# Loading a layer group's weights one phase earlier, and row sums from a column of ones

**Profile.** One profiled execution on the slowest core, in us unless ns is written; L12 is line 12 of the kernel. 1 busy time (PEld: TensorE's weight loads), 2 busy tenths in 40 slices (PEclk: granted clock), 3 DMA queues, 4 the chain that ended last, 5 costly groups with the idle time before them and its releaser, 6 DMA issues. The chain is left out here.

```text
span 2350.2 us, 34546 instructions
## 1 busy us (share of the span) xinstructions
PE 1889.3 (80%) x13155; PEld 1381.3 (59%) x13155; DVE 1318.0 (56%) x2826; ACT 952.4 (41%) x2591; POOL 384.2 (16%) x387
## 2 busy tenths in 40 slices
PE   6888878788888594069899899999988888885990
PEld 2555566676666341064678775677866666664560
DVE  6788844444445547843755614745536488467345
ACT  2122234332324247411755523737516833861332
POOL 0244410000000001024530001420020012003005
PEclk9999979898999797589999999999999899898995
DMA  5000055050310100021000000000020100002334
GB/s 183 1 0 1 0 212 212 2 208 5 144 70 1 41 1 0 0 73 47 2 2 18 1 1 1 2 1 2 1 63 24 51 20 34 2 1 68 100 106 119
DMA packets 66717, 106.77 MB, mean 45 GB/s; under 512 B 13792, under 2 KB 48823, under 8 KB 66551
## 3 DMA queue, kind: packets, MB, share of 16 engines
q1 hardware_dynamic: 63194, 96.04, 12.1%
q0 software_dynamic: 3072, 8.39, 1.2%
q10 hardware_dynamic: 288, 0.13, 0.0%
HBM read 52.20 MB, written 52.35 MB: 44 GB/s over the span
## 5 line engine op out<-in xcount | busy, mean ns | idle before, releaser
L587 ACT ACTIVATE second_P<-banks,second_most 128x120 f32<-128x120 f32 (+2 forms) x512 | 193.3, 418 | 32.1 <-DVE second_most L625 26.8
L625 DVE TENSOR_REDUCE second_most<-banks 128x2 f32<-128x256 f32 (+1 forms) x192 | 104.2, 585 | 51.0 <-PE banks L513 50.9
L609 POOL TENSOR_TENSOR second_P<-second_P,second_ri 128x256 f32<-128x256 f32 (+1 forms) x128 | 102.7, 828 | 183.4 <-DVE second_ri L630 183.3
L625 DVE TENSOR_REDUCE third_most<-banks 128x2 f32<-128x512 f32 x128 | 81.1, 685 | 90.6 <-PE banks L501 90.4
L587 ACT ACTIVATE third_P<-banks,third_most 128x256 f32<-128x256 f32 x256 | 118.4, 492 | 15.4 <-DVE third_most L625 15.4
L1774 POOL TENSOR_TENSOR sq_out<-S,q 128x512 f32<-128x512 f32 x64 | 90.6, 1422 | 182.9 <-ACT S L1756 182.9
L587 ACT ACTIVATION_READ_ACCUMULATOR second_P<-banks,second_most 128x1 f32 x512 | 118.1, 233 | 0.0
L501 PE MATMUL banks<-second_kT,second_qT 16*128 16x120 f32 (+2 forms) x1024 | 98.8, 321 | 1.3 <-issue 1.1
L1756 ACT ACTIVATE S<-work 128x512 f32<-128x512 f32 x64 | 40.4, 631 | 145.3 <-DVE work L1671 145.3
L1706 PE MATMUL banks<-work,minus_same_block 128*128 128x512 f32 x128 | 71.8, 645 | 32.2 <-DVE work L1663 32.2
L249 POOL TENSOR_TENSOR first_rstd<-first_mv,minus_half 128x2 f32<-128x2 f32 x32 | 22.5, 702 | 460.5 <-DVE first_mv L237 460.5
(11 more groups left out here) (463 smaller groups left out, 4676.7 us busy)
## 6 DMA issues: line engine op xcount, KB each, us to landing
rows<-zero_rows SPq DMA_DIRECT2D x4, 9728.0 KB, 30.0
xr<-rows SPq DMA_DIRECT2D x47, 128.0 KB, 2.1
rows<-yr SPq DMA_DIRECT2D x47, 128.0 KB, 1.7
first_mask_u<-in_mask SPq DMA_DIRECT2D x16, 240.0 KB, 2.9
first_maskT_u<-in_maskT SPq DMA_DIRECT2D x8, 480.0 KB, 6.1
xT_all<-in_xT SPq DMA_DIRECT2D x4, 512.0 KB, 7.1
x_all<-in_x SPq DMA_DIRECT2D x1, 2048.0 KB, 14.2
f<-in_w2f SPq DMA_DIRECT2D x2, 1024.0 KB, 8.8
```

Source lines behind the costliest of these rows:

```text
L587: act.activation(b.P[s][:, at_j, cols], ps[:, at_j, cols], ACT.Exp, bias=b.most[s][:, at_j, n * TILES + t:n * TILES + t + 1], accum_out=b. ...
L609: pool.tensor_tensor(exps, exps, b.ri[s][:, t, head:head + 2].unsqueeze(2) .to_broadcast([P, 2, cols.stop - cols.start]), ALU.mult).then_i ...
L625: dve.tensor_reduce(dst, src, X, ALU.max, negate=True).then_inc(g(L + "_mx", s), 1)
```

**Timings so far.**

| | before |
|---|---|
| median of 3 runs | 2351.05 us (2349.21 to 2357.55) |
| profiled execution, its own time | 2352.02 us |
| its span | 2350.2 us |
| mean granted TensorE clock | 0.908 |
| TensorE matmul busy | 1889.3 us, 80% |
| VectorE busy | 1318.0 us, 56% |
| ScalarE busy | 952.4 us, 41% |
| GpSimd busy | 384.2 us, 16% |
| ScalarE reads of the accumulator, second group | 512, 118.1 us, mean 233 ns |
| ScalarE copy of 128x1024, third group | 64, 66.1 us, mean 1035 ns |
| VectorE copy of 128x512, second group | 96, 66.1 us, mean 688 ns |

**Computes.**

```python
# second group: causal attention, masked attention over a context, ternary feed-forward
def L2_attn(x):      # 16 heads, keys of 16, values of 64 per head, causal
    ...
def L2_xattn(q, ctx, mask):                       # 120 context tokens
    w = softmax(where(mask, q @ k.T * SCALE, -1e9)) * mask
    return (w / maximum(w.sum(-1), 1e-9)) @ v @ Wo.T
def L2_ffn(x):
    quantize = lambda W: clip(round(W / (mean(abs(W)) + 1e-5)), -1, 1)
    return relu(x @ quantize(W1).T + b1) @ quantize(W2).T + b2
# third group, first layer: attention with rotary positions, 256 keys, no mask
def L3_attn(x):
    return softmax(rot(q) @ rot(k).T * scale) @ v @ W_out + b_out
```

**Change tried.** The second group's query and key weights, ternary weights and masks are placed in buffers that also live through the quantised layer, and are loaded there behind that layer's own weights. The values' weights stay in the second group, loaded first. The matmul that makes the scale moves to a later place, into another sample's bank. In `L2x` and `L3a` the exponentials no longer give row sums; the values' slots have a column of 1.0, so the product with the values holds the row sum in column 16 of each slot, and the reciprocal is taken from there. In `L3a` the copy of two banks of transposed exponentials, one ScalarE instruction before, becomes one bank on ScalarE and one on VectorE.

```diff
@@ units_pe
-        if not h.alone:
-            pe.wait_ge(g(L + "_pT2", s), g.at(L + "_pT2", u + 1))
+        pe.wait_ge(g(L + "_pT2", s), g.at(L + "_pT2", u + 1))
@@ units_act
-                           accum_out=b.ri[s][:, t, head:head + 1]).then_inc(g(L + "_e", s), 1)
+                           accum_out=b.ri[s][:, t, head:head + 1] if h.halves == 2 else None)\
+               .then_inc(g(L + "_e", s), 1)
-        banks, ks = (2 if h.alone else 1), h.keys[0][1]
-        act.wait_ge(g(L + "_pt", s), g.at(L + "_pt", 2 * u + banks))
-        act.activation(b.PT[s][0:ks, 0:banks, :], ps[0:ks, 0:banks, :], ACT.Copy).then_inc(g(L + "_pT", s), 1)
+        act.wait_ge(g(L + "_pt", s), g.at(L + "_pt", 2 * u + 1))
+        ks = h.keys[0][1]
+        act.activation(b.PT[s][0:ks, 0, :], ps[0:ks, 0, :], ACT.Copy).then_inc(g(L + "_pT", s), 1)
@@ units_dve
-        if not h.alone:
-            ...
+        dve.wait_ge(g(L + "_pt", s), g.at(L + "_pt", 2 * u + 2))
+        dve.tensor_copy(b.PT[s][0:ks, 1, :], ps[0:ks, 1, :]).then_inc(g(L + "_pT2", s), 1)
...
-        dve.wait_ge(g(L + "_e", s), g.at(L + "_e", len(h.cells) * h.units))
-        if floor:
-            link(dve.tensor_scalar(ri, ri, floor, None, ALU.max))
-        link(dve.reciprocal(ri, ri))
...
         dve.wait_ge(g(L + "_ot", s), g.at(L + "_ot", 1))
+        if floor:
+            link(dve.tensor_scalar(ri, rows[:, :, :, DH], floor, None, ALU.max))
+            link(dve.reciprocal(ri, ri))
+        else:
+            link(dve.reciprocal(ri, rows[:, :, :, DH]))
@@ context_dve
+    if again:
+        dve.memset(b.vn[s][0:SK, 0, :].rearrange("p (h w) -> p h w", w=SLOT)[:, :, DH], 1.0)
@@ up_and_gate, SyncE, behind the loads of the quantised layer
+        for dst, source in b.before_second:
+            sp.dma_start(dst, source).then_inc(b.second_in, 16)
@@ clear_slots, per stream
+        pool.wait_ge(cleared, 4 * s + 3)
+        pool.memset(b.vn[s][:, :, :].rearrange("p t (h w) -> p t h w", w=SLOT)[:, :, :, DH], 1.0).then_inc(cleared, 1)
@@ new
+def second_weights(nc, b, ctx):
+    ...
+    aqk, f1, f2 = sb("aqk", [P, DC, 2 * D]), sb("f1", [P, DC, FF2]), sb("f2", [P, FF2 // P, D])
+    sm8, causal32 = sb("sm8", [P, TILES, SK], U8), sb("causal2", [P, P])
+    b.before_second = [(aqk[:, :, :], chunked(d["w2aqk"])),
+                       (f1[:, :, :], chunked(d["w2f1"])), (f2[:, :, :], chunked(d["w2f2"])),
+                       (causal32[:, :], d["causal"]), (sm8[:, :, :], d["smask"].rearrange("(t p) k -> p t k", p=P))]
@@ phase_second
+                sp.dma_start(av[:, :, :], chunked(d["w2av"])).then_inc(g("in_values"), 16)
-            spot = b.ps[0][:, 1, 0:2]
+            spot = b.ps[STREAMS - 1][:, 1, 0:2]
+            def pe_first(pe):
+                yield 5
+                pe.wait_ge(g("sums"), 2)
+                pe.matmul(spot, lhsT=b.ones[:, :], rhs=gam[:, :], start=True, stop=True).then_inc(g("gamma"), 1)
...
-                if n == 0:
-                    pe.wait_ge(g("gammas"), 1)
                 if n < STREAMS:
-                    pe.wait_ge(g("in_qk"), landed["qk"])
-                    pe.wait_ge(g("in_v"), landed["v"])
+                    pe.wait_ge(b.second_in, 16 * len(b.before_second))
                     pe.wait_ge(g("masks"), 2)
...
+                    if n < STREAMS and part == at + causal + 3.6:
+                        pe.wait_ge(g("in_values"), 16)
@@ phase_third
-        h3a = Units("L3a", [(0, P), (P, P)], (1.2, 1.5, 2, 0, 1.1, 1, 0.8, 0.6), alone=True)
+        h3a = Units("L3a", [(0, P), (P, P)], (1.2, 1.5, 2, 0, 1.1, 1, 0.8, 0.6))
-                pool.dma_reset(range_of(scattered))
+                for sem in scattered:
+                    pool.dma_reset(range_of([sem]))
```

More of the change, by code:

```diff
@@ L437, with __init__ @@
 class Units:
-    def __init__(self, L, keys, places, halves=1, mask=None, ob=1, alone=False):
+    def __init__(self, L, keys, places, halves=1, mask=None, ob=1):
         self.L, self.keys, self.halves, self.mask, self.ob = L, keys, halves, mask, ob
-        self.alone = alone
         self.per = 2 if len(keys) == 1 else 1
@@ L630, in units_dve @@
             dve.reciprocal(ri[:, :, head:head + 2], ri[:, :, head:head + 2]).then_inc(g(L + "_r", s), 1)
-        if not h.alone:
[L632 to L635, removed]
+        yield at + u * h.unit + h.at_out_of
+        dve.wait_ge(g(L + "_pt", s), g.at(L + "_pt", 2 * u + 2))
+        ks = h.keys[0][1]
+        dve.tensor_copy(b.PT[s][0:ks, 1, :], ps[0:ks, 1, :]).then_inc(g(L + "_pT2", s), 1)
         yield at + u * h.unit + h.at_output
@@ L643, in units_dve @@
     if h.halves == 1:
-        yield at + h.last + 0.5
-        dve.wait_ge(g(L + "_e", s), g.at(L + "_e", len(h.cells) * h.units))
-        if floor:
-            link(dve.tensor_scalar(ri, ri, floor, None, ALU.max))
-        link(dve.reciprocal(ri, ri))
         yield at + h.last + 1
@@ L692, in plus_bias, with context_dve @@
     return dve.tensor_tensor(dst, src, bias, ALU.add)
-def context_dve(dve, g, b, s, L, at, bias=None):
+def context_dve(dve, g, b, s, L, at, bias=None, again=False):
     yield at + 3.9
     dve.wait_ge(g(L + "_pkv", s), g.at(L + "_pkv", 1))
+    if again:
+        dve.memset(b.vn[s][0:SK, 0, :].rearrange("p (h w) -> p h w", w=SLOT)[:, :, DH], 1.0)
     kv = b.ps[s][0:SK, CROSS_BANKS[L]["kv"], :]
@@ L2514 @@
 LAG = 3
+def second_weights(nc, b, ctx):
+    sb = lambda n, shape, dt=F32: ctx.enter_context(nc.sbuf_tensor(n, shape, dt))
+    d = b.dram
+    aqk, f1, f2 = sb("aqk", [P, DC, 2 * D]), sb("f1", [P, DC, FF2]), sb("f2", [P, FF2 // P, D])
+    sm8, causal32 = sb("sm8", [P, TILES, SK], U8), sb("causal2", [P, P])
+    b.second_weights = (aqk, f1, f2, sm8, causal32[:, :])
+    b.before_second = [(aqk[:, :, :], chunked(d["w2aqk"])),
+                       (f1[:, :, :], chunked(d["w2f1"])), (f2[:, :, :], chunked(d["w2f2"])),
+                       (causal32[:, :], d["causal"]), (sm8[:, :, :], d["smask"].rearrange("(t p) k -> p t k", p=P))]
 def phase_second(nc, b):
@@ L2537, in phase_second @@
         b.vn = [a[:, 0:1, 0:NH * SLOT] for a in b.vw]
-        aqk, av, ao = sb("aqk", [P, DC, 2 * D]), sb("av", [P, DC, NH * DV2]), sb("ao", [P, NH * DV2 // P, D])
+        aqk, f1, f2, sm8, causal32 = b.second_weights
+        av = sb("av", [P, DC, NH * DV2])
+        ao = sb("ao", [P, NH * DV2 // P, D])
         xq, xk, xv, xo = (sb(n, [P, DC, D]) for n in ("w2xq", "w2xk", "w2xv", "w2xo"))
-        f1, f2 = sb("f1", [P, DC, FF2]), sb("f2", [P, FF2 // P, D])
         b.b1, row_b2 = sb("b1", [P, FF2 // P]), sb("row_b2", [P, D])
-        causal32, b.causal = b.r[3][:, 0, 0:P], sb("causalb", [P, P], BF16)
-        sm8 = sb("sm8", [P, TILES, SK], U8)
+        b.causal = sb("causalb", [P, P], BF16)
         b.smask = sb("smask", [P, TILES, SK], BF16)
@@ L2551, in phase_second @@
         b.heads = {"L2a": h2a, "L2x": h2x}
[L2553 to L2557, removed]
+        loads = [("two", ao[:, :, :], chunked(d["w2ao"])), ("two", xq[:, :, :], chunked(d["w2xq"])),
                  ("two", xk[:, :, :], chunked(d["w2xk"])), ("two", xv[:, :, :], chunked(d["w2xv"])),
@@ L2577, in _ @@
             def _(sp):
+                sp.dma_start(av[:, :, :], chunked(d["w2av"])).then_inc(g("in_values"), 16)
                 for k, (name, dst, src) in enumerate(loads):
-                    if name == "two" and loads[k - 1][0] != "two":
+                    if k == 0:
                         for n in range(STREAMS):
@@ L2609, in _ @@
                 in_order([pool_first(pool)] + [pool_program(pool, n) for n in range(NB)])
-            spot = b.ps[0][:, 1, 0:2]
+            spot = b.ps[STREAMS - 1][:, 1, 0:2]
[3 more added lines that the diff above has]
+                pe.matmul(spot, lhsT=b.ones[:, :], rhs=gam[:, :], start=True, stop=True).then_inc(g("gamma"), 1)
             def pe_program(pe, n):
                 s, gn, at = n % STREAMS, Sample(g, n, n // STREAMS, SECOND), place(n)
-                if n == 0:
+                if n == STREAMS - 1:
                     yield at
-                    pe.wait_ge(g("sums"), 2)
-                    pe.matmul(spot, lhsT=b.ones[:, :], rhs=gam[:, :], start=True, stop=True).then_inc(g("gamma"), 1)
+                    pe.wait_ge(g("gammas"), 1)
                 yield from enter_pe(pe, gn, b, s, 0, at, "L2f_x")
-                if n == 0:
-                    pe.wait_ge(g("gammas"), 1)
                 if n < STREAMS:
-                    pe.wait_ge(g("in_qk"), landed["qk"])
-                    pe.wait_ge(g("in_v"), landed["v"])
+                    pe.wait_ge(b.second_in, 16 * len(b.before_second))
                     pe.wait_ge(g("masks"), 2)
@@ L2642, in _ @@
             def _(pe):
-                in_order([pe_program(pe, n) for n in range(NB)])
+                in_order([pe_first(pe)] + [pe_program(pe, n) for n in range(NB)])
             def act_program(act, n):
@@ L2665, in dve_first @@
                 yield -10
-                dve.wait_ge(g("in_masks"), landed["masks"])
```

(18 more changed lines are left out.)

**Forecast.** The prediction took TensorE to stand still for loads at the second group's start, and TensorE and ScalarE to be nearly full in the uncausal attentions. 16 + 16 + 4 - 3 = 33 us less gave 2318 us, range 2298 to 2337.

**Effect.** Change in run time: -2.3%.

The changed kernel took 2298.59 us (median of 4 runs, 2296.64 to 2302.99) against 2352.80 us of the kernel before in the same measurement: a ratio of 0.9774, 95% interval 0.9752 to 0.9795. That is 54 us less, where 33 us were forecast; the time lies 0.6 us inside the low end of the forecast range of 2298 to 2337 us. In a later measurement the same two kernels gave 0.9775 (0.9746 to 0.9803).

The account below looks back on a forecast made before the run.

Parts of the forecast that it names:

- The loads, 16 us forecast: Start of the second group: with weights and masks already there, projections start near 1048 us instead of 1064.17, 16 us saved.
- `L2x`, 4 us forecast: Second group's uncausal attention: TensorE needs 3.1 of 3.2 us per unit, so 4 us saved over 32 units.
- `L3a`, 16 us forecast: Third group's attention: ScalarE sheds 0.8 us per unit, TensorE needs about 2.7 of 3.1; 0.25 us credited to each of 64.
- VectorE's queue, the way to a slower kernel: Third group: copies behind long maxima add 0.69 us to each of 64 units, about 2378 us; chance of slower 0.04.
- 3 us of side costs: Later reciprocals, writes of 1.0 and last resets: some 3 us lost.

**Why the prediction was right in direction and too small.**

The changed kernel took 2298.59 us where 2318 us, 33 us less than before, were forecast with a range of 2298 to 2337. The time is inside that range by 0.6 us only, which owes something to luck; the gain was sized too small, 33 against 54 us.

The main cause of the 54 us is the row sums: with them alone moved to the column of 1.0 the kernel took 2327.06 us against 2356.57 us of the kernel before, a ratio of 0.9873 or about 30 us (24 to 36 by its interval). The early loads alone gave a ratio of 0.9911, about 21 us (15 to 27), and the divided copy alone 0.9984, about 4 us (its interval reaches zero). The three add up to 55 us, and the whole change gave 53 to 54. With intervals this wide that does not exclude some action on each other: in the third group the row sums alone gave 11.8 us and the divided copy alone 4.1, and both together 23.1 to 23.4 us in three profiles and 15.9 in one.

- **The loads, 16 us forecast.** It was said that TensorE stands still for the ternary weights and the masks, and that projections could start near 1048 us. The stretch from the start of the second group to `L2x` went from 213.4 to 196.1 us, 17.3 us less; with the loads alone it was 17.1 us less and nothing changed in the attentions. The mechanism was right, and the size was 1 us short.
- **`L2x`, 4 us forecast.** It was said that TensorE, busy 45.8 of 50 us, needs 3.1 of the 3.2 us that a unit takes, so that a faster ScalarE could bring only the rest. This step failed, and not in TensorE's need but in the time that a unit took. A distance of 3.2 us can be read inside a round (a round is one unit of each of the four samples), as between two of ScalarE's copies at 1279.68 and 1282.84 us. From round to round it was 16.2 us, 4.05 us per unit, and in a full round TensorE waited about 2 us for the copy that stands behind two samples' exponentials. TensorE was busy 14.2 us of that round with its clock at 0.90. Without the reads the round is 13.2 us, 3.3 us per unit, and the same 193 matmuls keep TensorE busy 12.7 us. The stretch fell by 14.3 us (479.8 to 465.5). When half of the exponentials of the changed kernel's `L2x` read their sum again, the stretch was 7.6 us longer and the waits 1.2 us, about halfway between 2.2 and 0.5; when all did, it was 20 us or more longer in the profile (486.7 us against 465.5 and 466.4), and the median time rose by 11.8 us. The wait is a link in a chain, and each read lengthens it by about 0.09 us: 16 reads stand ahead of the copy that TensorE waits for, 1.5 us, and the wait fell by 1.5 to 1.7 us. No engine was full for that: in the 16.2 us of a round ScalarE was busy 13.3 and TensorE 14.2 us.
- **The clock, which the prediction left out.** About half of those 14 us are not waiting. From the first mask matmul of `L2x` to its last, TensorE was busy 8.0 us less with the same matmuls and idle 7.0 us less. Behind a wait of 2.18 us the 16 transposes took 3.07 us; behind 0.47 us they took 1.96 us, and the granted clock over the second turn of `L2x` went from 0.95 to 1.00. The two levels are 1.2 and 2.4 GHz. The waiting repeats closely from profile to profile and the clock's part less so: over these stretches TensorE was idle 23.4 to 24.2 us in the four kernels with all reads and 16.5 to 17.0 us in the three profiles without, and busy 377.8 to 383.9 against 369.9 to 371.3 us. The Trainium skill says in "TensorE: Matmul & The Clock Gate", section "What's actually happening", that "the default state is throttled, and activity releases the throttle"; by that rule, removing idle time pays twice, and the trace agrees, with 7.0 us less idle time and 8.0 us less busy time.
- **`L3a`, 16 us forecast.** It was said that TensorE needs 2.7 of 3.1 us per unit and that 0.25 us could be credited to each of 64. This has the same fault: TensorE's need was right, but from round to round a unit took 3.42 us (13.70 us for four), not 3.1. Where the clock stayed up a round fell to 11.05 us, 0.66 us per unit. The third group gave 15.9 us in the first profile of the changed kernel, and 23.1 to 23.4 us in its second profile and in the two kernels that read sums again in `L2x` alone. So the agreement of the first with 16 is chance: in one round of each of its two turns the clock fell for some 12 us. The exponential's new distance was sized right, 0.36 us against an estimate of 0.35. The reads carry most of it: in the two attention stretches 6.3 + 9.6 us with the row sums alone, 3.8 + 3.6 us with the divided copy alone, of which 4.1 and 3.4 us came back in the stretches behind them.
- **VectorE's queue, the way to a slower kernel.** It was said that copies on VectorE, queued behind long maxima, could cost 0.69 us in each of 64 units and make the kernel slower. In part this happened: TensorE's waits for VectorE's copy of the output in the second turn of `L3a` rose from 7 waits of at most 0.6 us to 6 or 7 of 1.2 us, 3.8 to 6.4 or 7.6 us in total. But the waits for ScalarE fell there from 14.4 to 2.6 or 2.9 us, which outweighed it.
- **3 us of side costs.** The later reciprocals, the writes of 1.0 and the resets were charged 3 us. The stretch behind the third group took 221.2 us before and 220.9 or 220.5 after. With the reciprocals and the writes of 1.0 in their new places and all reads of `L2x` given back, TensorE was idle as long as in the kernel before, 24.2 against 24.1 us. None of the 3 us is visible.

Together: 17.3 + 14.3 + 15.9 to 23.4 + about 0.5 us give 48 to 55 us, where 16 + 4 + 16 - 3 = 33 were forecast; the measured 54 us lie in that. Of the missing 21 us about 10 are `L2x`, up to 7 the third group, and 3 the side costs that did not show. What stays open is where TensorE's clock falls and for how long: with the same instructions TensorE's busy time in one stretch differed by 7.9 us between two executions. The clock's part was read from traces alone; no experiment filled the waits without shortening them.

**What to carry to other kernels.**

When several samples take turns on the engines, do not compare the work per unit of two engines inside a round (a round is one unit of each sample); measure from one round to the next and look for the wait that returns in each. The Trainium skill gives the same advice for gaps in "Perfetto Trace Analysis", section "Optimization Strategy": find the gaps on the engine of interest and the instruction that ends them; here that view (about 2 us behind ScalarE's copy in a full round of the masked attention) gives the size that the balance of busy times missed. A short wait on TensorE should be priced with the clock behind it, here about as much again (7.0 us of waiting, 8.0 us of clock), and a row sum that the value product can hold in an unused column spares ScalarE about 0.09 us per exponential at no visible cost.

**What the runs showed of the hardware that was not expected.**

- Waits of 0.47 us once in 13 us left TensorE's granted clock at 1.00 over the second turn of `L2x` in all three profiles without the reads there. With waits of 1.2 us it was 0.98, with waits up to 2.2 us 0.93 to 0.97 in the four kernels that have them. The clock does not follow the sum of the waits: in that turn it was 0.97 with 6.0 us of waiting for ScalarE (divided copy alone) and 0.93 with 4.1 us (early loads alone).
- In `L3a` the same pattern of waits was followed by full clock in most rounds, by slow transposes in some (3.26 us for 16), and in the changed kernel's first profile by a low clock for some 12 us, once in each turn. TensorE was busy 15.73 of 15.80 us around the second of these, at a granted clock of 0.57: it stayed low with hardly a gap in the work, which a rule that activity releases the throttle does not explain. The Trainium skill calls the ramp "run-variable" in "TensorE: Matmul & The Clock Gate", section "What's actually happening"; the two profiles of one kernel here agree, with a granted clock of 0.91 and 0.97 in the same stretch.
- Two small VectorE instructions at the start of the second group, a cast of 128x128 and an operation on 128x240, took 1.84 and 1.83 us where they had taken 0.35 and 0.34. So it was in all four kernels with the early loads (1.82 to 1.84 us) and in none of those without. GpSimd's clears of 128x2048, 1.80 us each, had just begun in the one case and were ending in the other. No run took the clears away, so the cause is open; the projections wait for these instructions.
- The time up to the second group lay between 1038.7 and 1050.7 us in eight profiles, with the same instructions in front of it but for five DMA issues; two executions of the changed kernel gave 1039.9 and 1050.7 us.
